# Two-layer modulated transformer: the split queries and keys kept in DRAM as six rows side by side

## The edit

The DRAM tensor of the parts gets six rows instead of three for every channel, and each half of the tokens is kept apart, so that the six rows of a channel and half lie side by side. A piece is stored by three transfers (parts in order, then the two and the one that repeat), where it was one. A stack is loaded by four transfers (queries and keys, two halves), where it was sixteen; each takes all 96 partitions. The semaphore counts follow. In the scheduler the costs of the three SyncE jobs, `REACH` and `WEIGHTS` have other values, so the order of jobs on the engines is built anew.

```diff
--- before.py
+++ after.py
@@ -37,7 +37,8 @@
 
 NPART = 3
 PAIRS = ((1, 0), (0, 1), (0, 0))
-STACK = HD * (NPART + len(PAIRS))
+ROWS6 = NPART + len(PAIRS)
+STACK = HD * ROWS6
 
 
 def part_at(k, part):
@@ -169,7 +170,7 @@
         jobs.append(job("dve", "split_d", i, u, cost=0.95, after=[("split_a", i, u)]))
         jobs.append(job("act", "split_b", i, u, cost=0.72, after=[("split_d", i, u)]))
         jobs.append(job("pool", "split_c", i, u, cost=1.45, after=[("split_b", i, u)]))
-        jobs.append(job("sp", "split_out", i, u, cost=0.1, lag=3.2, after=[("split_c", i, u)]))
+        jobs.append(job("sp", "split_out", i, u, cost=1.4, lag=3.0, after=[("split_c", i, u)]))
     return jobs
 
 
@@ -241,7 +242,7 @@
         ready.append(("score", gg - NSTACK, NSTEP - 1, HG - 1))
     if i % 2 and g == 1:
         ready.append(("vc", i // 2, 3))
-    jobs = [job("sp", "stack", gg, cost=1.0, lag=4.2, after=ready)]
+    jobs = [job("sp", "stack", gg, cost=1.9, lag=4.6, after=ready)]
     for half in range(CHUNKS):
         for n, (qt, heads) in enumerate(MAX_FILLS[half]):
             cols = (qt + 1) * P * len(heads)
@@ -253,7 +254,7 @@
                         kind="f32", banks="max"))
         jobs.append(job("dve", "split_m", gg, half, cost=1.5, after=[("turn_m", gg, half)] + [("maxima", gg - 1, half)] * (gg > 0),
                         frees=("turn_m", gg, half)))
-        jobs.append(job("sp", "maxima", gg, half, cost=0.2, lag=2.5, after=[("split_m", gg, half)]))
+        jobs.append(job("sp", "maxima", gg, half, cost=1.4, lag=2.1, after=[("split_m", gg, half)]))
     return jobs
 
 
@@ -303,11 +304,11 @@
 HOME = {"wide": (0, 1), "score": (2, 3, 4), "max": (0, 1), "side": (6, 7), "pair": (6, 7)}
 SPARE = {"wide": (6, 7), "score": (), "max": (6, 7), "side": (0, 1, 2, 3, 4), "pair": (0, 1, 2, 3)}
 SWITCH = 0.2
-REACH = 0.25
+REACH = 0.2
 QF = 3
 
 
-WEIGHTS = (0.8, 0.744, 1.395, 1.166, 1.25, 0.93)
+WEIGHTS = (0.76, 0.781, 1.167, 1.166, 1.25, 0.508)
 TURN = 8.0
 
 
@@ -707,7 +708,7 @@
         mod = mod_rows[:, 0:2 * MODS].rearrange("p (l m) d -> p l m d", l=2)
         mod_d = nc.dram_tensor("mod_d", [B, (2 * MODS + 2) * D], F32).ap()
 
-        parts_d = nc.dram_tensor("parts_d", [2, 2, D, NPART, T], BF16).ap()
+        parts_d = nc.dram_tensor("parts_d", [2, 2, CHUNKS, D, ROWS6, BANK], BF16).ap()
         base_d = nc.dram_tensor("base_d", [B, T, D], F32).ap()
         flat_d = nc.dram_tensor("flat_d", [B, T, D], F32).ap()
         xs_d = nc.dram_tensor("xs_d", [SLOTS, D], F32).ap()
@@ -791,7 +792,8 @@
         s_fin = [sem(f"result_stored{k}") for k in range(CB_SLOTS)]
 
         W_TOTAL = 16 * (9 + 4 + 1 + 4 + 3 + 2 + 2 * MP)
-        STACK_IN = 2 * (1 + len(PAIRS)) * 16
+        STACK_IN = 2 * 16
+        PART_OUT = 3 * 16
         NB_HID = INNER // FPB
 
         block = ctx.enter_context(nc.Block())
@@ -809,7 +811,7 @@
         def stored(eng, i):
 
             for p in s_pout[i % 2]:
-                eng.wait_ge(p, 32 * (i // 2 + 1))
+                eng.wait_ge(p, 2 * PART_OUT * (i // 2 + 1))
 
         def batches_end(eng):
 
@@ -891,8 +893,9 @@
             def split_out(i, u):
                 m, k, half = u // 4, u // 2 % 2, u % 2
                 sp.wait_ge(s_parts[i % 2], 8 * (i // 2) + u + 1)
-                sp.dma_start(parts_d[i % 2, k, m * P:(m + 1) * P, :, half * BANK:(half + 1) * BANK],
-                             split_in[i % 2][1][:, u % 4]).then_inc(s_pout[i % 2][u % 4], 16)
+                dst, parts = parts_d[i % 2, k, half, m * P:(m + 1) * P], split_in[i % 2][1][:, u % 4]
+                for at, first, n in ((0, 0, NPART), (NPART, 1 - k, 2), (NPART + 2, part_at(k, 0), 1)):
+                    sp.dma_start(dst[:, at:at + n], parts[:, first:first + n]).then_inc(s_pout[i % 2][u % 4], 16)
 
             def stack(gg):
 
@@ -903,18 +906,12 @@
                 if i % 2 and g == 1:
                     filled(sp, "vc", i // 2, 3)
                 for p in s_pout[i % 2]:
-                    sp.wait_ge(p, 32 * (i // 2) + 16 * (g // 2 + 1))
+                    sp.wait_ge(p, 2 * PART_OUT * (i // 2) + PART_OUT * (g // 2 + 1))
                 for half in range(CHUNKS):
-                    cols = slice(half * BANK, (half + 1) * BANK)
                     for k, dst in ((0, qs[slot]), (1, ks[slot])):
-                        rows_of = parts_d[i % 2, k, g * w:(g + 1) * w]
-                        sp.dma_start(dst[0:NPART * HD, half],
-                                     rows_of[:, :, cols].rearrange("(g d) n t -> (d n) g t", d=HD))\
+                        sp.dma_start(dst[0:STACK, half],
+                                     parts_d[i % 2, k, half, g * w:(g + 1) * w].rearrange("(g d) n t -> (d n) g t", d=HD))\
                           .then_inc(s_stack[slot][half], 16)
-                        for r, pair in enumerate(PAIRS):
-                            sp.dma_start(dst[(NPART + r) * HD:(NPART + r + 1) * HD, half],
-                                         rows_of[:, part_at(k, pair[k]), cols].rearrange("(g d) t -> d g t", d=HD))\
-                              .then_inc(s_stack[slot][half], 16)
 
             def maxima(gg, half):
 
@@ -1314,7 +1311,7 @@
                 if u == 0 and i >= 2:
                     stored(act, i - 2)
                 if u >= 4:
-                    act.wait_ge(s_pout[i % 2][u % 4], 32 * (i // 2) + 16)
+                    act.wait_ge(s_pout[i % 2][u % 4], 2 * PART_OUT * (i // 2) + PART_OUT)
                 if u >= QF:
                     act.wait_ge(s_parts[i % 2], 8 * (i // 2) + u - QF + 1)
                 add = bqk[:, k, m:m + 1] if i % 2 else 0.0
```

## The computation

```python
def _shaped_attention(x, W_attn, alpha, beta, gamma):      # first attention of layer 1
    q, k = jnp.split(jnp.einsum('btc,oc->bto', x, W_attn), 2, axis=-1)
    ...                                                    # 16 heads of 16 channels
    scores = jnp.einsum('bhqd,bhkd->bhqk', q, k) * hd ** (-0.5)
    att = jax.nn.softmax(jnp.where(tril, scores, -jnp.inf), axis=-1)
    shaped = beta * att + alpha * Id[None, None] - gamma * MC[None, None]
    return jnp.einsum('bhqk,bhkd->bhqd', shaped, v)
...
def _attention(h, Wq, bq, Wk, bk, Wv, bv, Wp, bp):         # second attention of layer 1
    q, k, v = split(h @ Wq + bq), split(h @ Wk + bk), split(h @ Wv + bv)
    att = jnp.einsum('bhqd,bhkd->bhqk', q, k) / jnp.sqrt(jnp.float32(hd))
    att = jax.nn.softmax(jnp.where(causal, att, -jnp.inf), axis=-1)
    return jnp.einsum('bhqk,bhkd->bhqd', att, v) @ Wp + bp
```

## The kernel as it stood

| | before |
|---|---|
| median of 3 runs | 3262.48 us (3260.66 to 3271.61) |
| the profiled execution's time | 3258.61 us |
| its span | 3256.9 us |
| TensorE matmul busy | 2559.5 us (79%) |
| VectorE busy | 1713.9 us (53%) |
| ScalarE busy | 1259.9 us (39%) |
| GpSimd busy | 675.3 us (21%) |
| DMA | 181.41 MB, mean 56 GB/s |

### Profiler output for the unedited kernel

The page is one execution under the profiler, slowest core; times in us unless marked ns, Lnnn a source line. Parts: engine busy times, 40 slices in busy tenths (PEclk is TensorE's granted clock), DMA queues, the critical chain, the costliest instruction groups (busy, mean ns, idle before and its releaser), DMA issues.

```text
span 3256.9 us, 46933 instructions
## 1 busy us (share of the span) xinstructions
PE 2559.5 (79%) x15311; PEld 1557.3 (48%) x15312; DVE 1713.9 (53%) x3088; ACT 1259.9 (39%) x2939; POOL 675.3 (21%) x821
## 2 busy tenths in 40 slices
PE   2365789888999989899996888998687159999980
PEld 1133444445444445444443444443343159999970
DVE  6015645768655578666566766665464112222226
ACT  0111234444555443355453345644444023333320
POOL 1002330224410134140112411131201520000016
PEclk8677989899999989899997999998798579999995
DMA  3600030002321211122100112210220821111116
GB/s 107 140 0 0 13 93 21 21 1 59 106 40 21 40 32 49 30 75 52 40 21 32 59 21 54 65 41 31 71 48 14 330 83 37 37 35 35 35 54 182
DMA packets 202649, 181.41 MB, mean 56 GB/s; under 512 B 63258, under 2 KB 193114, under 8 KB 202330
## 3 DMA queue, kind: packets, MB, share of 16 engines
q1 hardware_dynamic: 196318, 162.26, 18.6%
q0 software_dynamic: 6144, 16.79, 1.6%
HBM read 113.38 MB, written 64.81 MB: 55 GB/s over the span
## 4 chain that ended last, share of the span: by engine, by line
PE 46%; issue 23%; DVE 10%; POOLq 6%; POOL 5%; SPq 3%; DMA 3%; DVEq 2%; ACT 2%; ACTq 0%
PE ps L2113 8%; PE ps L2126 7%; PE ps L2021 6%; PE ps L2069 5%; PE ps L2051 4%; DVE mcol L1653 4%; PE ps L1921 3%; PE ps L1894 3%; PE ps L1937 2%; DMA ks<-parts_d 2%; POOL cmb L1197 2%; POOL xs_d L1185 2%; SPq L915 1%; PE ps L2024 1%; PE ps L1965 1%
## 5 line engine op out<-in xcount | busy, mean ns | idle before, releaser
L1340 ACT ACTIVATE er<-ps 128x512 f32<-128x512 f32 (+3 forms) x1536 | 657.1, 495 | 641.9 <-PE ps L2055 296.3
L1653 DVE TENSOR_REDUCE mcol<-ps 128x1 f32<-128x768 f32 (+6 forms) x704 | 694.0, 1026 | 339.9 <-PE ps L2024 331.3
L2021 PE MATMUL ps<-ks,qs 96*128 96x512 bf16 (+3 forms) x1536 | 416.6, 352 | 125.7 <-DMA ks<-parts_d 72.5
L2051 PE MATMUL ps<-qs,ks 99*128 99x512 bf16 (+3 forms) x1536 | 446.4, 345 | 30.9 <-ACT er L1340 18.1
L2069 PE MATMUL ps<-er,vg 128*32 128x512 f32 (+3 forms) x3072 | 323.0, 507 | 5.2 <-ACT er L1340 4.2
L2021 PEld LDWEIGHTS ps<-ks,qs 96*128 96x128 bf16 x1536 | 132.8, 104 | 307.0 <-DVE mcol L1653 140.0
L2051 PEld LDWEIGHTS ps<-qs,ks 99*128 99x128 bf16 x1536 | 149.7, 101 | 249.5 <-ACT er L1340 146.4
L2113 PE MATMUL ps<-xgT,w1c 128*128 128x128 f32 x2272 | 268.2, 277 | 1.1 <-DVE w1c L1787 1.1
L2113 PEld LDWEIGHTS ps<-xgT,w1c 128*128 128x128 f32 x2272 | 262.2, 194 | 1.5 <-issue 1.4
L2126 PE MATMUL ps<-W2s,midT 128*128 x1136 | 256.8, 379 | 0.0
L2024 PE MATMUL ps<-mask_q,identb 128*128 128x128 bf16 x1024 | 232.3, 239 | 0.0
(11 more groups left out here) (257 smaller groups left out, 3530.4 us busy)
## 6 DMA issues: line engine op xcount, KB each, us to landing
parts_d<-split_p SPq DMA_DIRECT2D x64, 384.0 KB, 2.9
qs<-parts_d SPq DMA_DIRECT2D x64, 192.0 KB, 3.2
qs<-parts_d SPq DMA_DIRECT2D x192, 64.0 KB, 3.0
ks<-parts_d SPq DMA_DIRECT2D x64, 192.0 KB, 3.5
ks<-parts_d SPq DMA_DIRECT2D x192, 64.0 KB, 3.3
xs_d<-zero SPq DMA_DIRECT2D x1, 9088.0 KB, 45.1
xg<-xs_d SPq DMA_DIRECT2D x71, 128.0 KB, 2.0
ys_d<-yo SPq DMA_DIRECT2D x71, 128.0 KB, 1.7
```

Source lines behind the costliest of these rows:

```text
L1340: act.activation(er[:, piece % ER, off:], ps[:, bank, off:], ACT.Exp, scale=SCALE1).then_inc(s_read["act"], 1)
L1653: dve.reduce_max(units, part, AX.X, negate=True).then_inc(s_read["dve"], 1)
L2021: mm = pe.matmul(part, qs[slot][0:STACK, half, hh, qt % 4 * P:(qt % 4 + 1) * P], ks[slot][0:STACK, lo // BANK, hh, 0:n], start=True, stop= ...
L2051: mm = pe.matmul(ps[:, bank, off:], ks[slot][0:STACK + NPART, kt // 4, hh, kt % 4 * P:(kt % 4 + 1) * P], qs[slot][0:STACK + NPART, qc, hh, ...
```

## Expected

The prediction took the span up to about 2,500 us, where the change acts, as bound by TensorE. It summed -50 for earlier stacks, +10 for stores and +10 returned to -30 us: 3,232 us, range 3,195 to 3,264 us.

## Measured

Change in run time: -2.9%.

The changed kernel took 3168.43 us (median of 4 runs, 3164.52 to 3171.85) against 3261.93 us before (median of 4 runs): a ratio of 0.9707 with a 95% interval of 0.9685 to 0.9728, so 93.5 us (2.9%) faster. The profiled execution has a span of 3170.1 us, 86.8 us less than before.

A forecast was written before the change was run, and what follows sets the result against it.

The forecast's parts named there:

- the score matmul's wait for the loaded stack: Attention lanes: TensorE's largest idle time with a single cause, 72.5 us in 27 waits, 2.7 us each.
- time is won only by removing idle time of TensorE: Span up to about 2,500 us: TensorE is busy nine tenths in most slices, so only its idle time can be won.
- How much sooner a stack would be there: Stack load: half 0 in about 1.5 to 2.3 us sooner, times 27, 40 to 62 us.
- the doubled stores: 64 stores, 384 KB to 768 KB each: up to about 25 us, mostly hidden behind other lanes; +10 in the sum.
- 10 us would return as waits for VectorE's maxima: Attention lanes: part of the stacks' gain returns as waits for the maxima, 42.5 us already; +10 in the sum.
- the terms for the transfers: Stack loads and stores: about -50 for earlier stacks, +10 for the stores, +10 returned, so -30 us.
- the new order would be worth 15 us either way: All engines' job order: nearer costs put fewer matmuls before an unfinished load; other weights better or worse by some 15 us.

## Afterwards

### Why the forecast had the direction right and the size wrong

The forecast was 30 us faster, and it was 93.5 us faster, outside the range of 3,195 to 3,264 us. A stack is the queries and keys of four heads, loaded from DRAM in two halves before TensorE's matmuls on them; a stack wait is TensorE idle at the first of these matmuls because the load has not landed.

**Main cause of the measured outcome: the order of jobs on the engines, not the transfers.** The new order with the old transfers took 3172.7 us (ratio to before 0.974); the new transfers in the old order took 3239.1 us (0.994). So the order carries about 84 us and the transfers about 21 us in the old order; they overlap, as both take away the same stack waits. The two together give 0.971; the transfers' share on top of the new order, some 11 us by the ratios, is no larger than the intervals (0.9716 to 0.9766 and 0.9685 to 0.9728).

**That the score matmul's wait for the loaded stack is what there is to win: right for two thirds.** It was 72.5 us before and 13.0 us after, 59.5 us of the 86.8 us by which the span shrank. But the forecast said that time is won only by removing idle time of TensorE, and 29.4 us came as shorter matmul time.

**How much sooner a stack would be there: too high.** The forecast added issue and landing of half 0 to about 7 us before, and to 4.8 to 5.8 us with two transfers that take 4 to 5 us to land, and got 1.5 to 2.3 us per stack, 40 to 62 us in all. By its own figures the low end is 3.6 + 3.3 - 0.8 - 5 = 1.1 us, about 30 us in all. In the traces half 0 had landed 6.5 us after its first issue before (median of 32 stacks) and 5.8 us after it with the transfers alone changed: the figure for before was too high, since landing counts from the start of the last issue and not from its end, and the new one was at the slow end. So half 0 was usable about 0.8 us sooner, and the transfers alone gave 21 us. What issue gained, 3.6 to 1.0 us for half 0, the landing took back for the greater part.

**That the doubled stores would cost about 10 us, and that 10 us would return as waits for VectorE's maxima: nothing of it shows.** With the new transfers in the same order SyncE's own wait for the stores ahead of a stack was 9.6 us in six waits, where it had been 12.2 us in five, and the waits for the maxima were 42.1 us, where they had been 42.5 us. So the terms for the transfers, -50 + 10 + 10 = -30 us, came near the -21 us measured only because gain and costs were both put too high.

**That the new order would be worth 15 us either way: this is the step that failed.** It was named, and so was its effect, fewer matmuls that meet an unfinished load; but its size was a guess, it stood at nothing in the sum, and it was the largest term, 84 us. The scheduler before took a stack to be there 5.2 us after its load began (cost 1.0, lag 4.2), but where TensorE waited for it half 0 was there after 6.6 us (median). So it put the first matmul of the stack behind only 4.2 us of other work (median of 32 stacks), and since TensorE takes its matmuls in the order given, all work behind it stood still too. With 6.5 us in the scheduler and the new weights TensorE comes to the same matmul after 6.5 us (old transfers) or 6.4 us (new). Of the 82.2 us by which the span shrank with the order alone, 53.1 us are these waits, 27.9 us are shorter matmul time, at a mean granted clock of 0.899 instead of 0.890, and the remaining 1.2 us is the balance of all other waits, among them 27.9 us less for ScalarE's layer norm (51.7 to 23.8) and 20.6 us more for GpSimd's rounding of the SwiGLU inputs (30.7 to 51.3). The Trainium skill says, in "TensorE: Matmul & The Clock Gate", section "Step-by-step: what each phase is for", that matmuls stay in program order and only weight loads are pulled ahead. The traces agree: in the kernel before TensorE idled 2.83 us from 1071.6 us on with the rest of its queue behind that one matmul.

The shorter matmul time belongs in part to the same waits. From mean clock and span, TensorE was at half clock (1.2 GHz) for about 717 us before and 641 us with the order alone. Inside the attentions of layer 1 (from 480 us on) 35 stretches at half clock, 287 us in all, were granted before; 17 of them, 95.6 us, began within 4 us of the end of a stack wait of over 1 us, as at 1075 us. With the order alone it was 4 of 27 stretches, 30.7 of 208 us. So a stack wait seems to cost more than its own length; that is read from these rows, and no run separates wait and clock.

**But the corrected cost alone is not the gain.** With only the stack's cost corrected in the kernel before, TensorE came to the matmul after 5.6 us, the stack waits were still 41.0 us and the kernel was slower (3273.7 us, 1.004), since 21.9 us came back as waits for the maxima and 16.8 us as waits for GpSimd's rounding. The three costs and the lane weights have to be seen together. With the new transfers throughout:

| | weights of before | new weights |
|---|---|---|
| costs of before | 3239.1 us (0.994) | 3305.9 us (1.014) |
| new costs | 3202.9 us (0.984) | 3168.4 us (0.971) |

With the old weights the three new costs are a gain (0.994 to 0.984); the new weights are a gain only with the new costs (0.984 to 0.971) and a loss without them (0.994 to 1.014). Moving one new weight from 0.76 to 0.77 also gave 0.984 (3205.8 us), with stack waits as low as ever (10.9 us). So read in this sequence, and by the ratios, the gain is about 21 us from the transfers, some 30 us from costs nearer to the truth and some 40 us from weights that suit just this order (34 us by the times themselves); another sequence would share it otherwise, as the corner at 1.014 shows. Which of the three new costs did most was not tried, beyond the stack's alone; nor was `REACH` apart from `WEIGHTS`. No weight was moved in the kernel before, so it stays open how far that order, too, was a lucky or unlucky one.

### What to carry to other kernels

When a diff changes numbers that only a scheduler reads, forecast it as a new kernel order: compare the latency the scheduler assumes with the one the trace shows (5.2 and 6.6 us here), and where it is too short, count the whole head-of-line wait (TensorE idle at one matmul, with all later ones behind it) as a possible gain, even if no transfer gets faster, and look whether the granted clock falls after such waits. Give such an order a wide range: here one weight moved by a hundredth was worth 37 us, and a wrong pair of costs and weights 138 us, more than the transfers themselves. And test it by crossing the two halves of the change, for a term that is "only the schedule" can be the larger part of the result.

### What the runs showed of the hardware

Merging sixteen transfers into four cut issue from 7.6 us to 2.0 us per stack (median), but the load was not much sooner usable: half 0 after 5.8 us instead of 6.6 us. In the changed kernel the four transfers of the stack loaded at 992.04 us landed one behind another; the view of the loading line over that stretch, with the shortest, median and longest time from issue to landing:

```profile
L912 SPq DMA_DIRECT2D qs<-parts_d x2: 452/466/479, 992.0 to 993.1; - x2
L912 SPq DMA_DIRECT2D ks<-parts_d x2: 478/479/480, 992.5 to 993.6; - x2
...
DMA to landing us min/median/max: 3.7/5.3/6.8
```

The first (384 KB) took 3.7 us and the last 6.8 us although it was issued only 1.54 us later: 992.04 + 3.7 = 995.7 us to 993.58 + 6.8 = 1000.4 us is 4.6 us for three more, about 1.5 us or 250 GB/s each (an estimate from these lines). The profile's busy share of the 16 DMA engines was 1.03 from 993.5 to 996 us and 1.10 from 996 to 998.5 us, that is full. So in this load, once issue was out of the way, the data movement itself set the time. The Trainium skill, in "DMA: Bandwidth & Descriptors", section "Anatomy of one DMA — SWDGE (gpsimd) path", gives a fixed part of about 2.0 us plus the bytes at 436 GB/s for one transfer issued by GpSimd. These four were issued by SyncE, so that fit was not made for them; for their 1.57 MB taken as one transfer it would be an estimate of 5.6 us, and this trace shows 8.3 us (992.04 to 1000.4), so here the measurement decides. Doubling what is stored to DRAM (64.8 to 90.0 MB written over the span) cost nothing that the waits for these stores show (12.2 us before, 9.6 us with the new stores in the same order).
